# Scaling of normalised rows moved from VectorE to ScalarE, column by column, in the first dense pass

**Profile.** The page is one execution under the profiler, slowest core; times in us unless marked ns, Lnnn a source line. Parts: engine busy times, 40 slices in busy tenths (PEclk is TensorE's granted clock), DMA queues, the critical chain, the costliest instruction groups (busy, mean ns, idle before and its releaser), DMA issues. The chain is left out here.

```text
span 3070.8 us, 19614 instructions
## 1 busy us (share of the span) xinstructions
PE 742.4 (24%) x3478; PEld 534.1 (17%) x3478; DVE 2023.7 (66%) x2590; ACT 636.8 (21%) x1034; POOL 2041.8 (66%) x1894
## 2 busy tenths in 40 slices
PE   5810000004676499972220000005200000000000
PEld 1100000004666356552220000005200000000000
DVE  6988987687767665654374058774598698657451
ACT  0011221112333343421110022221122223211110
POOL 4777777604777777706777277776677777637776
PEclk9955555556666555555555555555555555555555
DMA  3197566502334211100029933431223222100000
GB/s 114 39 322 242 180 243 227 190 0 80 136 125 143 72 30 31 30 14 12 15 24 79 77 104 107 139 121 50 60 72 85 60 76 76 49 11 14 15 14 14
DMA packets 154307, 267.94 MB, mean 87 GB/s; under 512 B 87656, under 2 KB 112314, under 8 KB 154146
## 3 DMA queue, kind: packets, MB, share of 16 engines
q1 hardware_dynamic: 92786, 198.90, 23.0%
q0 software_dynamic: 56448, 44.04, 8.4%
q10 hardware_dynamic: 5040, 24.69, 2.1%
HBM read 135.62 MB, written 137.21 MB: 89 GB/s over the span
## 5 line engine op out<-in xcount | busy, mean ns | idle before, releaser
L1286 DVE TENSOR_REDUCE var<-sq 128x28 f32<-128x1344 f32 x119 | 181.2, 1552 | 174.1 <-ACT sq L584 173.9
L847 PE MATMUL psG<-ident,tail 128*49 128x128 f32 x10 | 4.5, 447 | 1157.7 <-DVEq L1029 1157.7
L431 POOL DMA_INDIRECT ring<-edge_records,idx x196 | 233.6, 1192 | 70.0 <-issue 59.5
L471 POOL DMA_INDIRECT x_table<-sumb,idx x196 | 226.6, 1156 | 75.2 <-issue 56.5
L431 POOL DMA_INDIRECT ring<-h_by_src,idx x196 | 226.6, 1156 | 70.3 <-issue 59.2
L471 POOL DMA_INDIRECT out<-sumb,idx x196 | 227.3, 1160 | 68.9 <-issue 57.4
L431 POOL DMA_INDIRECT ring<-x_table,idx x196 | 225.1, 1148 | 70.1 <-issue 58.3
L431 POOL DMA_INDIRECT ring<-xa_table,idx x196 | 221.7, 1131 | 70.5 <-issue 58.6
L471 POOL DMA_INDIRECT y_table<-sumb,idx x196 | 217.3, 1109 | 68.4 <-issue 56.9
L584 ACT ACTIVATE sq<-du 128x1344 f32<-128x1344 f32 x126 | 164.6, 1320 | 438.1 <-DVE du L1280 412.9
L431 POOL DMA_INDIRECT ring<-y_table,idx x196 | 208.4, 1063 | 69.4 <-issue 57.6
(11 more groups left out here) (285 smaller groups left out, 3105.9 us busy)
## 6 DMA issues: line engine op xcount, KB each, us to landing
din<-in_xaux SPq DMA_DIRECT2D x56, 728.0 KB, 5.6
x_table<-do SPq DMA_DIRECT2D x56, 672.0 KB, 3.8
din<-x_table SPq DMA_DIRECT2D x56, 672.0 KB, 5.8
xa_table<-din SPq DMA_DIRECT2D x28, 728.0 KB, 3.7
y_table<-GX SPq DMA_DIRECT2D x28, 672.0 KB, 5.6
out<-do SPq DMA_DIRECT2D x28, 672.0 KB, 3.7
records_by_src<-ring ACTq DMA_DIRECT2D x14, 693.0 KB, 3.5
GX<-records_by_src ACTq DMA_DIRECT2D x14, 693.0 KB, 3.9
```

What stands on the lines that cost most here:

```text
L431: pool.indirect_dma_start(ring[:, h, t, 0:w], None, table, bass.IndirectOffsetOnAxis(ap=idx[:, h, t:t + 1], axis=0), **skip).then_inc(fill ...
L471: pool.indirect_dma_start(table, bass.IndirectOffsetOnAxis(ap=idx[:, h, t:t + 1], axis=0), stage[:, h, t, :], None, bounds_check=last_row, ...
L847: T.transpose(psG[0:D + 1, 0:P], tail[:, :], ident[:, :]).then_inc(S["pe_done"], 1)
L1286: V.tensor_reduce(var[:, h, :], sq[:, h, :, :], X, ALU.add).then_inc(S["var_ready"], 1)
```

**Timings so far.**

- Time, median of 3 runs: 3075.66 us (3068.93 to 3076.23)
- The profiled execution: time / span: 3072.58 / 3070.8 us
- Busy over the span: DVE, ACT, POOL: 66%, 21%, 66%
- Stretch 330 to 600 us, busy: DVE, ACT, POOL: 218.63, 63.28, 205.97 us
- Stretch 330 to 600 us: DMA share, moved: 0.65, 226 GB/s
- DVE scaling `do<-du,c2e,srs` (line 1299), 28 times: 44.1 us, 1615 ns each
- DVE centring of the pass (line 1280), 28 times: 42.4 us, 1555 ns each
- POOL index copies of successive halves begin at: 363.46, 385.76, 407.96, ... 451.28, 472.28, ... 559.66, 581.26 us
- POOL gather alone / to the next one's start: 0.94 / 0.94 + 0.30 us
- POOL gathers beside the pair's scaling and degree product: 1.58, 1.23, 1.41, 1.16 us
- First copies of this pass out of the ring begin / end: 338.15 / 339.37 us

**Task.**

```python
def _layernorm(x, axis=-1, eps=1e-05):
    m = jnp.mean(x, axis=axis, keepdims=True)
    v = jnp.var(x, axis=axis, keepdims=True)
    return (x - m) / jnp.sqrt(v + eps)

def _L0_gnn_ref(node_feat, edge_feat, src, dst, eps):
    m = jax.nn.relu(node_feat[src] + edge_feat)
    neigh = jax.ops.segment_sum(m, dst, num_segments=N_NODES)
    return (1.0 + eps[0]) * node_feat + neigh
...
x = _layernorm(x + _L0_gnn_ref(x, edge_attr_48, src, dst, L0_gnn_eps), axis=-1)
x = _layernorm(x + _L1_gnn_ref(x, src, dst, L1_gnn_W, L1_gnn_b), axis=-1)
```

**Modification.** In the first dense pass ScalarE multiplies each of a block's 28 columns (48 features of 128 nodes) by that column's own scalar per partition, in 28 instructions; VectorE folds the factor into the reciprocal. ScalarE does this between the roots of a pair and the copies out of the ring. VectorE's order becomes: first half of the next pair (sums, centring, into a second buffer for odd pairs), degree product of the pair before, second half of the next pair.

```diff
+        du_odd = gflat[:, 0:2 * R * D].rearrange("p (h c d) -> p h c d", h=2, d=D)
...
+            def scale_rows(of):
+                for h in range(2):
+                    act.wait_ge(scale_ready.sem, scale_ready.up())
+                    for c in range(R):
+                        nc.scalar.activation(do[:, h, c, :], of[:, h, c, :], ACT.Copy, scale=srs[:, h, c:c + 1]
+                                             ).then_inc(own.sem, own.add())
+                    act.wait_ge(own.sem, own.now())
+                    act.sem_inc(S["scaled"], 1)
...
                 for h in range(2):
-                    norm(pair, c2s[:, 0:1])
+                    rows_of = (du, du_odd)[h]
+                    norm([(k, rows_of[:, k, :, :]) for k in range(2)], c2s[:, 0:1])
+                    scale_rows(rows_of)
                     act.wait_ge(xs_free.sem, xs_free.up())
                     cols = bass.ds((2 * i + h) * H, H)
                     take(h, [(XS[:, cols, :], ring[:, h, :, 0:D]),
...
-            with loop(dve, NBLK, {own: 2 * NORM2, ld[0]: 2, ld[1]: 2, st[0]: 4, st[1]: 4,
-                                  squared: PER, std_ready: PER}) as i:
-                for q in range(PER // 2):
-                    for h in range(2):
-                        dve.wait_ge(ld[h].sem, ld[h].up())
-                    norm([(h, wide(h, XW), DU[h], DO[h]) for h in range(2)], factor=c2e[:, 0:1], free=True, stores=True)
-                    for h in range(2):
-                        V.tensor_tensor(dy[:, h, :, :], DO[h],
-                                        along(deg[:, bass.ds((PER * i + 2 * q + h) * R, R)]), ALU.mult
-                                        ).then_inc(S["out_ready"], 1)
-                        st[h].n += 32
+            def first_half(q):
+                u = (du, du_odd)[q]
+                for h in range(2):
+                    dve.wait_ge(ld[h].sem, ld[h].up())
+                    V.tensor_reduce(mu[:, h, :], wide(h, XW), X, ALU.add).then_inc(own.sem, own.add())
+                dve.wait_ge(own.sem, own.now())
+                for h in range(2):
+                    V.scalar_tensor_tensor(u[:, h, :, :], along(mu[:, h, :]), -1.0 / D, wide(h, XW), ALU.mult, ALU.add
+                                           ).then_inc(S["centered"], 1)
+
+            def second_half(free=True):
+                for h in range(2):
+                    dve.wait_ge(squared.sem, squared.up())
+                    dve.sem_inc(S["in_free"], 1)
+                    V.tensor_reduce(var[:, h, :], sq[:, h, :, :], X, ALU.add).then_inc(S["var_ready"], 1)
+                for h in range(2):
+                    dve.wait_ge(std_ready.sem, std_ready.up())
+                    one(V.reciprocal(srs[:, h, :], std[:, h, :]))
+                    one(V.tensor_scalar(srs[:, h, :], srs[:, h, :], c2e[:, 0:1], None, ALU.mult))
+                    dve.wait_ge(gone[h].sem, gone[h].now())
+                    dve.sem_inc(S["scale_ready"], 1)
+                    gone[h].n += 32
+
+            def by_degree(k):
+                for h in range(2):
+                    dve.wait_ge(scaled.sem, scaled.up())
+                    V.tensor_tensor(dy[:, h, :, :], DO[h], along(deg[:, bass.ds((2 * k + h) * R, R)]), ALU.mult
+                                    ).then_inc(S["out_ready"], 1)
+
+            first_half(0)
+            second_half()
+            with loop(dve, DBLK // 4 - 1, {...}) as i:
+                first_half(1)
+                by_degree(2 * i)
+                second_half()
+                first_half(0)
+                by_degree(2 * i + 1)
+                second_half()
+            first_half(1)
+            by_degree(DBLK // 2 - 2)
+            second_half()
+            by_degree(DBLK // 2 - 1)
```

More of the change, by code:

```diff
@@ L238, in bass_gnn @@
             "rec_ready", "rec_st", "srt_ready", "srt_st", "srt_ld",
-            "rb_st0", "rb_st1", "rb_ld0", "rb_ld1", "ring_read", "h2_ready", "h2_st", "by_src")}
+            "rb_st0", "rb_st1", "rb_ld0", "rb_ld1", "ring_read", "h2_ready", "h2_st", "by_src", "scale_ready", "scaled")}
         FROM_DMA = ("look", "g_ld", "g_fill", "g_st", "consts", "edges", "ea48", "xa_ld0", "xa_ld1", "ld0", "ld1",
@@ L619, in _ @@
             pair = [(0, du[:, 0, :, :]), (1, du[:, 1, :, :])]
+            scale_ready, = views("scale_ready")
+            def scale_rows(of):
[6 more added lines that the diff above has]
+                    act.sem_inc(S["scaled"], 1)
             xld = views("xa_ld0", "xa_ld1")
@@ L650, in _ @@
             function(deg[:, :])
-            with loop(act, NBLK, {own: 10, fill[0]: H, fill[1]: H, xs_free: 2, centered: PER, var_ready: PER}) as i:
+            with loop(act, NBLK, {own: 10 + 4 * R, fill[0]: H, fill[1]: H, xs_free: 2, centered: PER, var_ready: PER,
+                                  scale_ready: PER}) as i:
                 for h in range(2):
-                    norm(pair, c2s[:, 0:1])
+                    rows_of = (du, du_odd)[h]
+                    norm([(k, rows_of[:, k, :, :]) for k in range(2)], c2s[:, 0:1])
+                    scale_rows(rows_of)
                     act.wait_ge(xs_free.sem, xs_free.up())
@@ L1314, in _ @@
             one(V.scalar_tensor_tensor(c2s[:, :], c2e[:, :], 1.0 / D, c2e[:, :], ALU.mult, ALU.mult))
-            with loop(dve, NBLK, {own: 2 * NORM2, ld[0]: 2, ld[1]: 2, st[0]: 4, st[1]: 4,
-                                  squared: PER, std_ready: PER}) as i:
-                for q in range(PER // 2):
-                    for h in range(2):
-                        dve.wait_ge(ld[h].sem, ld[h].up())
-                    norm([(h, wide(h, XW), DU[h], DO[h]) for h in range(2)], factor=c2e[:, 0:1], free=True, stores=True)
-                    for h in range(2):
-                        V.tensor_tensor(dy[:, h, :, :], DO[h],
-                                        along(deg[:, bass.ds((PER * i + 2 * q + h) * R, R)]), ALU.mult
-                                        ).then_inc(S["out_ready"], 1)
-                        st[h].n += 32
+            scaled, = views("scaled")
@@ new lines, in _ @@
+            gone = views("st0", "st1")
+            for h in range(2):
+                gone[h].n = 16 * DBLK // 2
+            def first_half(q):
[7 more added lines that the diff above has]
+                                           ).then_inc(S["centered"], 1)
@@ new lines, in by_degree @@
+            def by_degree(k):
+                for h in range(2):
+                    dve.wait_ge(scaled.sem, scaled.up())
+                    V.tensor_tensor(dy[:, h, :, :], DO[h], along(deg[:, bass.ds((2 * k + h) * R, R)]), ALU.mult
+                                    ).then_inc(S["out_ready"], 1)
+            HALF1, HALF2 = 2, 4
+            first_half(0)
+            second_half()
+            with loop(dve, DBLK // 4 - 1, {own: 2 * (HALF1 + HALF2), ld[0]: 2, ld[1]: 2, gone[0]: 4, gone[1]: 4,
+                                           squared: 4, std_ready: 4, scaled: 4}) as i:
+                first_half(1)
[4 more added lines that the diff above has]
+                second_half()
@@ L1327, in _ @@
+            first_half(1)
+            by_degree(DBLK // 2 - 2)
+            second_half()
+            by_degree(DBLK // 2 - 1)
+            for h in range(2):
+                st[h].n = gone[h].n
             dve.wait_ge(kept.sem, kept.up(2 * NBLK))
```

**Forecast.** ScalarE's unoverlapped cycle was taken to replace GpSimd as pacer: 5.8 + 13.6 + 1.5 = 20.9 us, fourteen from 333.3 us ending at about 626 against 606.3. With 19 us coming through, it predicted 3094 us, range 3073 to 3124.

**Outcome.** Change in run time: +0.24%.

| | before | after |
|---|---|---|
| Time, median of 30 runs each | 3072.42 us (3067.64 to 3079.57) | 3080.18 us (3075.65 to 3083.35) |
| Profiled execution, span | 3070.8 us | 3078.3 us |
| First row sum of the dense pass | 328.68 us | 326.75 us |
| VectorE goes on behind the pass (factor `t<-dg`) | 606.46 us | 613.45 us |
| Stage, from one to the other | 277.8 us | 286.7 us |

The changed kernel is slower by 7.8 us: ratio 1.0024, interval 1.0018 to 1.0029. The stage is 8.9 us longer.

A forecast was written before the change was run, and what follows sets the result against it.

The forecast's parts named there:

- the work taken off VectorE is mostly slack: First dense pass: GpSimd sets the pace, so the 3.2 us of scaling leaving VectorE in each pair are mostly slack.
- 0.24 us a column: ScalarE's scaling: 0.15 us for a 48-wide copy plus the per-partition scale's extra (0.41 against 0.315 us); 13.6 us a pair.
- a cycle of 5.8 + 13.6 + 1.5 = 20.9 us: ScalarE per pair: first square to copies 5.8 us, 56 columns 13.6, five copies and gap 1.5, with nothing overlapping.
- the stage starts where it did and ends at 626 us, 19 late, and all of it comes through: Dense pass: fourteen ScalarE cycles from 333.3 us end at about 626 against 606.3; 19 us reach VectorE's next stage.
- the gather ring, which ScalarE's five copies empty, is first released at about 354 us instead of 339.3: Gather ring, dense pass: the first release moves from 339.3 to about 354 us, so GpSimd can't run ahead.
- one wide pair less on VectorE lets GpSimd's turn (one half of the gather ring: an index copy and 14 gathers) shrink by 0.8 us: GpSimd's index turns, 21 to 22 us against 17.4 undisturbed: less contention from VectorE returns about 0.8 us.
- The other way: ScalarE's columns hide their scale reads, 0.15 us each; cycle 15.9, GpSimd ends near 600, kernel 3069 us; faster given 0.09.

**Why the direction was right and the size too large.**

The kernel is slower because ScalarE's fixed sequence for each pair (squares, roots, 56 column instructions, five copies) became the longest chain of the stage. Its cycle is 20.17 us, 12.95 of it columns and 2.6 short waits at the hand-overs that belong to the chain (1.5 of them for VectorE's sums of squares), and fourteen cycles take 282 us. Before, the stage ended when GpSimd's gathers did; from its first row sum it took 277.8 us, now 286.7, and the kernel went from 3072.42 to 3080.18 us. Eight more column instructions a pair made the cycle 1.43 us longer and the stage 20.0 us, so nothing else covers for ScalarE there. With 28 of the 56 columns back on VectorE the loss was gone (ratio 0.9985 to the kernel before), and with all of them back, the new order kept, too (0.9982). With two wide activations in place of the 56 instructions (they leave out the factors of all columns but the first of a block) the stage was 12.0 us shorter, all of it at its two ends: 12.2 instead of 19.9 us from the first to the second squares, 14.3 instead of 19.8 behind the last. The cycles between did not shrink, because there VectorE, which waited 5.6 us in each pair for its loads, took 20.3 us a pair.

- **Forecast: the work taken off VectorE is mostly slack.** Right. VectorE had 39 us less to do between 330 and 600 us and spent them waiting for loads and for ScalarE.
- **Forecast: 0.24 us a column, from a 48-wide copy's 0.15 us and 0.09 more for a scale read from SBUF.** Right to 5%: 0.231 us. The sum then used 13.6 us for 56; they took 12.95.
- **Forecast: a cycle of 5.8 + 13.6 + 1.5 = 20.9 us.** The mechanism was right; this is the step that was mis-sized. Squares to first column, with the gap behind the columns, measured 5.5 to 5.8 (mean 5.57), the columns 12.95, the copies and the gap behind them 1.5 to 1.8 (mean 1.65): 20.17. Of the 0.73 us too many 0.65 are the columns; fourteen times 0.73 are 10 us. In a stage where the new chain exceeds the old one by 3%, an error of 4% in the chain is larger than half the answer.
- **Forecast: the stage starts where it did and ends at 626 us, 19 late, and all of it comes through.** The last copies ended at 613.3 and VectorE went on at 613.5, 7.0 late; the kernel as a whole was 7.8 late, so what there was came through. Of the 12 us between 19 and 7, 10 are the cycle, and 2 are that the stage had begun 1.9 us earlier. Every kernel with the new code began it at 326.0 to 327.0 us instead of 328.68, on all chips, and ran the seven passes behind it at about 15.7 us instead of 15.91 (the kernel before was traced on the first chip alone). The traces show no reason for either. The forecast also started from a median of three runs, 3075.66 us, 3.2 above that of thirty. So 3094 us were 14 too many: 10.6 in the rise, 3.2 in the start. The kernel's 3080.18 us lies inside the range of 3073 to 3124, but that the range held says little: it rose by 7.8 us where 18 were forecast.
- **Forecast: the gather ring, which ScalarE's five copies empty, is first released at about 354 us instead of 339.3, so GpSimd can't run ahead.** The release came at 351, and GpSimd did idle 12.6 us. But that was not the cause: with the copies put ahead of the scaling GpSimd ended 21.8 us earlier, and the stage gained 1.9 us.
- **Forecast: one wide pair less on VectorE lets GpSimd's turn (one half of the gather ring: an index copy and 14 gathers) shrink by 0.8 us.** Right: from its third index copy to its last a turn took 21.97 us before and 21.05 after. The mean gather went from 1131 to 1095 ns, 0.5 us in a turn of 14, and the index copy from 0.79 to 0.20 us. The Trainium skill, page "SBUF — State Buffer", section "Who interferes with whom", says that a VectorE instruction with two SBUF inputs contends with a GpSimd instruction that reads SBUF. The trace agrees for the index copy: 1.25 us where it met the centring, 0.20 where it met only a row sum.
- **The other way: with cheap columns ScalarE's cycle would be 15.9 us, GpSimd would set the end near 600 us, and the kernel would take 3069 us.** (Its terms, 5.8 + 56 x 0.15 + 1.5, add up to 15.7.) The condition did not hold, a column cost 0.231 us. Forced by two wide activations instead of 56, the size came out, by luck: the stage ended at 601.2 us and the ratio was 0.9986. The mechanism did not: GpSimd had ended its gathers at 587.7, and ScalarE never waited for a gathered row. The cycle stayed at 20.3 us, with VectorE waiting 5.6 us in a pair for loads that were issued behind the stores and took 9.3 us to land. With all scaling on VectorE the pairs kept about 20.1 us even while three of GpSimd's turns took 23.6, 21.6 and 21.6. Why the loads land so late stays open: an order with loads ahead of stores was not tried.

**What to carry to other kernels.**

Per-partition scalars that differ by column cost one instruction a column; price the train by its start-to-start time, 0.23 us for 48 elements here, and add it to everything that stands in the same engine's fixed order. Freeing an engine that waits, at the cost of one whose chain becomes the longest, loses time even when the second was idle three quarters of the stage. When the new chain comes out within some per cent of the old pacer, forecast a small change: the term errors are as large as the difference. And relieving that engine alone would give back only what the next chain allows: here 12 us at the ends of the stage and nothing in its cycles.

**What the runs showed that was not expected.**

- Two pacers of the same length: the cycle was 20.17 us with 56 column instructions and 20.3 with two wide ones. Adding work (21.60 us) showed which held in the changed kernel. With the copies out of the ring put ahead of the scaling, ScalarE's own cycle was 19.5 us for five pairs, and then the loads held it at 20.15.
- Loads issued behind the stores took 9.3 us to land with two wide activations; in the kernel before, about 9 us apart, 6.2 us. In the changed kernel, as close to the last store but with the stores spread over 3 us, it was 6.9.
- The new order with the scaling left on VectorE was faster than the kernel before, 0.9982. Its stage was 1.4 us shorter than the one traced on the first chip; where the rest of the 5.7 us lies is not shown, as the kernel before was not traced on the same chip.
